# Layer 0's ternary feed-forward weights: loaded behind group 0's operands, summed at the opening's end, cut by VectorE in 12 pieces in groups 1 to 3; the second half of x loaded early

## The chip, the core and the metric

One core of a Trainium2 chip. The metric is the device time of one execution in microseconds (us). Three runs of the kernel before took 1118.72, 1122.21 and 1123.28 us. Engines: PE is TensorE (its weight loads are listed as PEld), DVE is VectorE, ACT is ScalarE, POOL is GpSimd, SP is SyncE. SP, ACT and POOL each issue DMAs on a queue of their own.

## The reference

Two transformer layers with post-layernorm on x of 2 x 1024 x 256, all float32. Layer 0 has causal attention with 16 heads of 16, and a SiLU-gated feed-forward (256 to 1024 to 256) with ternary weights; layer 1 has a masked ALiBi attention and a plain gated feed-forward.

```python
def ternary_quant(w):
    scale = jnp.mean(jnp.abs(w)) + 1e-8
    q = jnp.clip(jnp.round(w / scale), -1.0, 1.0) * scale
    return w + jax.lax.stop_gradient(q - w)
wu, wg, wd = ternary_quant(W_up), ternary_quant(W_gate), ternary_quant(W_down)
hidden = silu(x @ wu.T) * (x @ wg.T)         # layer 0's feed-forward
out = hidden @ wd.T
x = layernorm(x + attention0(x)); x = layernorm(x + out)   # then layer 1
```

Each of the three weights needs the sum of |w| over the whole matrix before any of its elements can be cut to -1, 0 or 1.

## The kernel before

**Stages.** Per layer: an *opening* (q, k, v projections), eight *groups* of attention (4 heads of one batch each), and the feed-forward. This change concerns layer 0's opening and its groups 1 to 3.

**Opening** (`opening_of`, class `Projection`). PE transposes x ("turn", L532, 8 steps of four transposes), multiplies it by the projection weights ("unit", L561, 16 steps of 128 x 512, and "v", L541, 8 steps). Each q or k unit is split into three bfloat16 parts (ACT L408, DVE L491, ACT L432, then DVE L438 in the first half or POOL L445 in the second) that SP stores to DRAM (`send`, L364) and loads again by group (`load`, L602 and L612, twelve DMAs for a group). The first half of the opening handles batch 0; its units 0 to 3 feed groups 0 and 1. When group 0's operands are back, PE and DVE start group 0's 32 *maxima*: a PE score (L964) into one of two PSUM slots, then a DVE row maximum (L871). The second half of the opening (batch 1: 4 turns, 8 units, 4 v steps and a flush) is spread between these maxima by a rule: with n maxima so far, ceil(items x n / 30) items are done. Then DVE splits the maxima ("parts", L884), PE turns them (L1032), DVE copies them ("rows", L894), SP sends them (L698), and PE's first exponent step (L978) waits for that.

**Ternary weights.** The three raw matrices (1 MB each) are loaded by POOL (L766) once x's chunk 1 has landed. ACT sums |w| ("abs", L425, 128 x 2048) before units 2, 4 and v 2. PE adds the three sums over the partitions ("total", L568), DVE makes the scales and thresholds (L499, L503), and two DVE instructions per matrix write the cut weights ("ternary", L506: w below the lower threshold, L509: w above the upper one, minus that). The first matrix is cut before unit 6, the two others after v 3; all of that stands in DVE's queue ahead of the first maximum.

**Other loads.** SP loads x's chunks 0 and 1 at the start and chunks 2 and 3 (L724) behind group 0's operand loads. POOL's loads of identb, tri, keep and bias (L768 to L772) stand behind the raw weights in its queue; DVE's first maximum waits for them.

**Groups** (`plan`). A group is 12 *quads*. In a quad PE makes four exponent inputs (L978, two PSUM banks), ACT exponentiates (L932), POOL masks the diagonal (L804), PE multiplies by v (L1005). Between the exponent steps, PE and DVE work on the maxima of the next group but keep to the two PSUM slots: score k waits for maximum k - 2. So DVE's queue and PE's are bound to each other step by step. SP's loads of later groups wait for the end of a group.

Of the kernel before, what the change touches and what calls it, by code (L numbers as in the profile page):

```python
# [17 lines left out]
ALU = mybir.AluOpType  # L18
# [7 lines left out]
P = 128  # L26
# [22 lines left out]
CUT_QUADS = (6, 8)  # L49
RESIDUAL_GROUP = (1, 3)  # L50
# [74 lines left out]
def plan(layer, group):  # L125
# [10 lines left out]
    for n, (half, kt) in enumerate(quads):  # L136
# [16 lines left out]
        if n == 1 and not last:  # L153
            steps.append(("stage", 0, 1))
        if group <= 2 and layer.index == 1 and n in CUT_QUADS:

            steps.append(("cut", 2 * group + CUT_QUADS.index(n), 0))
# [17 lines left out]
def opening_of(layer, proj):  # L175
# [6 lines left out]
    if layer.index == 0:  # L182

        for j, step in enumerate((("unit", 2), ("unit", 4), ("v", 2))):
            first.insert(first.index(step), ("abs", j))
        at = first.index(("unit", 6))
        first[at:at] = [("total", 0), ("threshold", 0), ("ternary", 0)]
        first += [("ternary", 1), ("ternary", 2)]
# [5 lines left out]
    return out + [("parts", 0, 1), ("rows", 0, 1)]  # L194
# [21 lines left out]
class Projection:  # L216
# [238 lines left out]
    def dve(self, dve, what, k):  # L455
# [48 lines left out]
        elif what == "ternary":  # L504
            dve.wait_ge(self.tern, 3 + 2 * k)
            nc.vector.tensor_scalar(self.below, self.raw[k], self.thr[:, 1, k:k + 1], None, ALU.is_lt  # L506
                                    ).then_inc(self.tern, 1)
            dve.wait_ge(self.tern, 4 + 2 * k)
            nc.vector.scalar_tensor_tensor(out=K.wffn[:, k, 0, :], in0=self.raw[k], scalar=self.thr[:, 0, k:k + 1],  # L509
                                           in1=self.below.bitcast(F32), op0=ALU.is_gt, op1=ALU.subtract  # L510
                                           ).then_inc(self.tern, 1)
# [105 lines left out]
def attend(nc, sem, sb, K, L, dram, prep):  # L617
# [43 lines left out]
    with ExitStack() as st:  # L661
# [28 lines left out]
        def _(sp):  # L690
# [25 lines left out]

            for u in range(4):
                proj.send(sp, u)
            proj.wait_sent(sp, 4)
            operands.load(sp, 0)  # L720
            if i == 0:

                for c in range(NC // 2, NC):
                    sp.dma_start(K.x[:, CT * c:CT * c + CT, :], xv[:, CT * c:CT * c + CT, :]  # L724
                                 ).then_inc(proj.x_loaded[c], 16)
# [31 lines left out]
        def _(pool):  # L757

            if i == 0:
                nc.gpsimd.memset(K.ones[:], 1.0).then_inc(proj.ones_set, 1)  # L760
                nc.gpsimd.memset(K.power[:], -0.5).then_inc(proj.ones_set, 1)

                pool.wait_ge(proj.x_loaded[1], 16)
                for j, wt in enumerate(dram.ffn[0]):
                    wt = wt.rearrange("(k p) n -> p k n", p=P)
                    pool.dma_start(proj.raw[j].rearrange("p (k n) -> p k n", k=wt.shape[1]), wt  # L766
                                   ).then_inc(proj.ffn_loaded, 16)
# [73 lines left out]
            zero = nc.gpsimd.to_reg(0.0) if i == 0 else None  # L841
# [698 lines left out]
```

## Time and profile before

| | us |
|---|---|
| median of three runs (1118.72 to 1123.28) | 1122.21 |
| the profiled execution | 1118.5 |
| its span | 1116.8 |
| PE busy | 996.9 (89%) |
| DVE busy | 704.0 (63%) |
| ACT busy | 600.9 (54%) |
| POOL busy | 341.0 (31%) |

The profiled execution is as short as the shortest of the three. Its stages in layer 0: from 0 to 40.64 us until group 0's first score, to 84.98 us until the first exponent step, group 0 to about 125.5 us, then groups of 33.0 us each. A busy share says which engine has the least room; which wait ends last in a stage has to be read from the stage itself.

### The profile page before, as it was taken

How to read it: one execution, taken by the hardware profiler on the slowest of the kernel's cores; microseconds unless marked ns; L12 is line 12 of the kernel's file. 1: busy time of each engine (PE TensorE's matmuls, PEld its weight loads, DVE VectorE, ACT ScalarE, POOL GpSimd, SP SyncE). 2: the span in 40 equal slices, each digit the busy share in tenths (PEclk: the TensorE clock that was granted, in tenths of full speed). 3: DMA queues.
4: the chain of work that ended last, by engine and by line, in shares of the span. 5: the costliest groups of instructions: out<-in, count | busy, mean ns of one | idle time of the engine just before them, and what ended most of it. 6: DMA issues, size and time to landing. Idle time of an engine off the chain costs nothing. (4 is left out here: it accounts for less than half of the span.)

```text
span 1116.8 us, 17952 instructions
## 1 busy us (share of the span) xinstructions
PE 996.9 (89%) x6546; PEld 519.4 (47%) x6546; DVE 704.0 (63%) x1549; ACT 600.9 (54%) x1184; POOL 341.0 (31%) x405
## 2 busy tenths in 40 slices
PE   7678999999988999665799999999999999899995
PEld 4332333333334888542233343433333344698885
DVE  2877777778725565466878787777777734225322
ACT  4335666676665334241357777777777676423320
POOL 3031322221211444400252543525234251324331
PEclk9898999999999999977889999999999999999998
DMA  7552120111000000042451331303021000000001
GB/s 248 165 170 68 58 58 16 44 58 58 2 2 1 1 1 1 1 164 66 138 171 41 119 121 40 122 1 122 22 101 36 1 1 1 1 1 20 19 1 38
DMA packets 32979, 64.19 MB, mean 57 GB/s; under 512 B 6079, under 2 KB 22351, under 8 KB 30516
## 3 DMA queue, kind: packets, MB, share of 16 engines
q1 hardware_dynamic: 31004, 58.07, 16.7%
q0 software_dynamic: 1072, 3.80, 1.0%
q10 hardware_dynamic: 816, 1.18, 0.3%
q8 instruction: 52, 0.85, 0.3%
q14 instruction: 35, 0.29, 0.1%
HBM read 50.45 MB, written 12.32 MB: 56 GB/s over the span
## 5 line engine op out<-in xcount | busy, mean ns | idle before, releaser
L932 ACT ACTIVATE prob<-ps 128x512 f32<-128x512 f32 (+6 forms) x896 | 442.8, 537 | 214.8 <-PE ps L978 207.1
L978 PE MATMUL ps<-qop,kop 98*128 98x512 bf16 (+15 forms) x1376 | 302.5, 291 | 21.1 <-ACT prob L932 7.6
L964 PE MATMUL ps<-kop,qop 96*128 96x512 bf16 (+3 forms) x896 | 255.5, 358 | 40.7 <-DVE maxes L871 21.1
L978 PEld LDWEIGHTS ps<-qop,kop 107*128 107x128 bf16 (+2 forms) x1376 | 114.4, 98 | 278.1 <-ACT prob L932 200.9
L1005 PE MATMUL ps<-prob,vst 128*32 128x512 f32 (+4 forms) x1792 | 211.2, 543 | 3.9 <-POOL prob L810 2.6
L871 DVE CUSTOM_DVE_ANT_0 sums<-ps,tri 128x128 bf16<-128x128 f32 (+7 forms) x256 | 183.7, 754 | 43.8 <-PE ps L964 42.5
L871 DVE CUSTOM_DVE_ANT_0 sums<-ps,alibi_table 128x960 bf16<-128x960 f32 x128 | 148.0, 1156 | 77.8 <-PE ps L964 63.4
L810 POOL TENSOR_TENSOR prob<-prob,keep 128x384 int32<-128x384 int32 (+2 forms) x144 | 122.8, 854 | 224.7 <-ACT prob L932 222.2
L1364 PE MATMUL ps<-xs,ffn_parts 128*128 128x512 f32 x640 | 150.4, 392 | 4.5 <-DVE hf L1338 2.3
L871 DVE CUSTOM_DVE_ANT_0 tri<-ps,alibi_table 128x960 bf16<-128x960 f32 x128 | 147.5, 1153 | 3.6 <-PE ps L964 3.6
L1364 PEld LDWEIGHTS ps<-xs,ffn_parts 128*128 128x128 f32 x640 | 119.0, 188 | 29.7 <-DVE hf L1338 3.1
L964 PEld LDWEIGHTS ps<-kop,qop 96*128 96x128 bf16 x896 | 78.6, 99 | 111.7 <-DVE maxes L871 56.4
L1286 POOL TENSOR_TENSOR hs<-hf,hs 128x512 fp32r<-128x512 f32 x64 | 82.3, 1290 | 150.2 <-ACT hs L1303 149.7
L804 POOL TENSOR_SCALAR_AFFINE_SELECT prob<-prob 128x512 f32<-128x512 f32 x64 | 40.9, 639 | 205.7 <-ACT prob L932 205.7
L1384 PE MATMUL ps<-ffn_parts,hs 128*128 128x256 f32 x640 | 81.1, 289 | 7.9 <-POOL hs L1286 7.9
L1384 PEld LDWEIGHTS ps<-ffn_parts,hs 128*128 128x128 f32 x640 | 79.9, 197 | 9.7 <-POOL hs L1286 9.5
L1303 ACT CAST hs<-hf 128x512 fp32r<-128x512 f32 x64 | 39.3, 614 | 72.9 <-PE ps L1384 64.5
L1005 PEld LDWEIGHTS ps<-prob,vst 128*32 128x32 f32 x1792 | 35.7, 108 | 50.9 <-issue 35.1
L1338 DVE SCALAR_TENSOR_TENSOR hf<-ps,sg 128x512 f32<-128x512 f32 x32 | 22.0, 690 | 46.5 <-PE ps L1364 46.5
L1310 ACT ACTIVATE sg<-ps 128x512 f32<-128x512 f32 x32 | 19.2, 598 | 53.9 <-PE ps L1364 53.9
L871 DVE DVE_READ_ACCUMULATOR2_ANT maxes<- 128x1 f32 x512 | 42.4, 83 | 0.0
L561 PE MATMUL ps<-prob,wqkv 128*128 128x512 f32 x80 | 39.8, 634 | 1.1 <-DVE staging L491 1.1
(99 smaller groups left out, 682.6 us busy)
## 6 DMA issues: line engine op xcount, KB each, us to landing
alibi_table<-in_table SPq DMA_DIRECT2D x32, 464.0 KB, 5.0
qop<-q_parts SPq DMA_DIRECT2D x96, 128.0 KB, 2.7
kop<-k_parts SPq DMA_DIRECT2D x48, 128.0 KB, 2.6
kop<-k_parts SPq DMA_DIRECT2D x48, 96.0 KB
q_parts<-qop SPq DMA_DIRECT2D x8, 384.0 KB, 2.9
q_parts<-kop SPq DMA_DIRECT2D x8, 384.0 KB, 3.5
x<-in_x SPq DMA_DIRECT2D x4, 512.0 KB, 6.0
out<-x SPq DMA_DIRECT2D x4, 512.0 KB, 3.0
```

The costliest lines, as they stand in the source:

```text
L561: last = nc.tensor.matmul(ps[:, self.bank(what, k), :], w[:, half, m * P:(m + 1) * P], src[:, half, t0:t0 + CH], start=(half == 0), stop=( ...
L804: nc.gpsimd.affine_select(out=cells, in_=cells, pattern=[[0, HG], [1, P]], compare_op=ALU.is_ge, fill=zero, base=0, channel_multiplier=-1) ...
L810: nc.gpsimd.tensor_tensor(bits, bits, keep[0:rows, off:off + b - a].unsqueeze(1) .to_broadcast((rows, MH, b - a)), ALU.mult).then_inc(mask ...
L871: nc.vector.tensor_tensor_reduce(out=sums[k % 2][:, lo:hi], in0=scores, in1=mask, scale=1.0, scalar=LOWEST, op0=ALU.add, op1=ALU.max, accu ...
L932: nc.scalar.activation(prob[0:rows, q % 2, k % HG, lo % CH:lo % CH + hi - lo], ps[0:rows, t_bank(n, k), lo % CH:lo % CH + hi - lo], ACT.Ex ...
L964: last = nc.tensor.matmul(ps[:, S_BANK + 2 * (k % S_SLOTS) + a // CH, a % CH:a % CH + b - a], qop[0:RD, par, h, i0:i0 + P], kop[0:RD, par, ...
L978: return nc.tensor.matmul(ps[0:rows, bank, a % CH:a % CH + b - a], lhs, rhs, start=start, stop=True, skip_group_check=True)
L1005: last = nc.tensor.matmul(ps[32 * h:32 * h + 32, O_BANK, lo % CH:lo % CH + hi - lo], vst[:, par, vt_, h % v_heads, :], prob[:, qd % 2, h, ...
L1286: nc.gpsimd.tensor_tensor(hs[:, e, 1, :], hf[:, u % 2, :], hs[:, e, 0, :].bitcast(F32), ALU.subtract).then_inc(h_lo, 1)
L1303: nc.scalar.copy(hs[:, e, 0, :], hf[:, u % 2, :]).then_inc(h_hi, 1)
L1364: last = nc.tensor.matmul(ps[:, 2 * (u % 2) + which, :], weights[a][:, k, e * P:(e + 1) * P], prep.xs[:, c % 2, b, k, :], start=(n == 0), ...
L1384: last = nc.tensor.matmul(ps[:, 4 + half, (j % 2) * D:(j % 2 + 1) * D], hs[:, e, b, j * P:(j + 1) * P], wdown[a][:, e, :], start=(n == 0), ...
```

## The change

- The raw weights' three loads leave the head of POOL's queue: POOL first waits for group 0's operands (`loaded[0]`) and then issues them. identb, tri, keep and bias are now issued at once, without the wait for x's chunk 1.
- SP issues x's chunks 2 and 3 as soon as chunk 1 has landed, ahead of its first store.
- The three abs steps leave the first half and become the last three items of the second (20 items over 30 maxima instead of 17). Total and threshold follow the last maximum, ahead of "parts".
- Ternary is now twelve steps of 512 columns (two DVE instructions each), in quads 2, 4, 6 and 8 of groups 1, 2 and 3.

```diff
+TERNARY_QUADS = (2, 4, 6, 8)
@@ plan
+        if 1 <= group <= 3 and layer.index == 0 and n in TERNARY_QUADS:
+            steps.append(("ternary", 4 * (group - 1) + TERNARY_QUADS.index(n), 0))
@@ opening_of
-        for j, step in enumerate((("unit", 2), ("unit", 4), ("v", 2))):
-            first.insert(first.index(step), ("abs", j))
-        at = first.index(("unit", 6))
-        first[at:at] = [("total", 0), ("threshold", 0), ("ternary", 0)]
-        first += [("ternary", 1), ("ternary", 2)]
+        behind += [("abs", j) for j in range(3)]
...
-    return out + [("parts", 0, 1), ("rows", 0, 1)]
+    weights = [("total", 0, 0), ("threshold", 0, 0)] if layer.index == 0 else []
+    return out + weights + [("parts", 0, 1), ("rows", 0, 1)]
@@ Projection.dve, "ternary"
+            j, cols = k // 4, slice(k % 4 * CH, (k % 4 + 1) * CH)
...
-            nc.vector.tensor_scalar(self.below, self.raw[k], self.thr[:, 1, k:k + 1], None, ALU.is_lt
+            nc.vector.tensor_scalar(self.below[:, cols], self.raw[j][:, cols], self.thr[:, 1, j:j + 1], None, ALU.is_lt
@@ SP
+                sp.wait_ge(proj.x_loaded[1], 16)
+                for c in range(NC // 2, NC):
+                    sp.dma_start(K.x[:, CT * c:CT * c + CT, :], xv[:, CT * c:CT * c + CT, :]
+                                 ).then_inc(proj.x_loaded[c], 16)
             for u in range(4):
                 proj.send(sp, u)
             proj.wait_sent(sp, 4)
             operands.load(sp, 0)
@@ POOL, at its start
-                pool.wait_ge(proj.x_loaded[1], 16)
-                for j, wt in enumerate(dram.ffn[0]):
...
@@ POOL, ahead of the opening's steps
+                pool.wait_ge(loaded[0], 16 * operands.loads)
+                for j, wt in enumerate(dram.ffn[0]):
...
```

ACT's queue in the first half, around units 2 to 4; `xs0,wsum<-raw` is an abs step. Before:

```order
L394 COPY v_all0<-ps 128x4x64 x2
L425 ACTIVATE xs0,wsum<-raw 128x2048
L408 ACTIVATE kop0<-ps 128x512
L432 CAST qop0<-staging0 128x512
L408 ACTIVATE kop0<-ps 128x512
L432 CAST kop0<-staging0 128x512
```

The same place after the change:

```order
L394 COPY v_all0<-ps 128x4x64 x2
L408 ACTIVATE kop0<-ps 128x512
L432 CAST qop0<-staging0 128x512
L408 ACTIVATE kop0<-ps 128x512
L432 CAST kop0<-staging0 128x512
```

The abs step in front of unit 2 is gone, as are those in front of unit 4 and v 2; all three now follow the last part of unit 15.

PE's queue at the opening's end, from the last unit on (`ps<-kop0,qop0` is a score, 128 to 512 columns a piece; `ps<-wqkv,prob0` the last v). Before:

```order
L561 MATMUL ps<-prob0,wqkv 128x512 x2
L964 MATMUL ps<-kop0,qop0 128x256
L964 MATMUL ps<-kop0,qop0 128x384
L541 MATMUL ps<-wqkv,prob0 128x256 x4
L964 MATMUL ps<-kop0,qop0 128x512 x2
L964 MATMUL ps<-kop0,qop0 128x128
L964 MATMUL ps<-kop0,qop0 128x512
L964 MATMUL ps<-kop0,qop0 128x256
L964 MATMUL ps<-kop0,qop0 128x512
L964 MATMUL ps<-kop0,qop0 128x384
L964 MATMUL ps<-kop0,qop0 128x512 x2
L1032 MATMUL ps<-identb,mpart0 128x128
```

The same engine and place after the change, from the last v on:

```order
L542 MATMUL ps<-wqkv,prob0 128x256 x4
L967 MATMUL ps<-kop0,qop0 128x512 x2
L967 MATMUL ps<-kop0,qop0 128x128
L967 MATMUL ps<-kop0,qop0 128x256
L967 MATMUL ps<-kop0,qop0 128x384
...
L967 MATMUL ps<-kop0,qop0 128x384
L967 MATMUL ps<-kop0,qop0 128x512 x2
L569 MATMUL ps<-wsum,ones 128x3
L1035 MATMUL ps<-identb,mpart0 128x128
```

Behind the last v stood the scores of five maxima (27 to 31); now those of nine (23 to 31) stand there, and the total comes between the last score and the turn of the maxima.

DVE's queue in group 1, quad 4 (`sums,maxes<-ps,tri` is a maximum of so many columns). Before:

```order
L871 ISA sums10,maxes0<-ps,tri 128x1024
L871 ISA maxes0 128x1
L871 ISA sums00,maxes0<-ps,tri 128x128
L871 ISA maxes0 128x1
L871 ISA sums10,maxes0<-ps,tri 128x256
L871 ISA maxes0 128x1
L871 ISA sums00,maxes0<-ps,tri 128x384
```

The same place after the change:

```order
L874 ISA sums10,maxes0<-ps,tri 128x1024
L874 ISA maxes0 128x1
L507 TENSOR_SCALAR xs0<-raw,thr 128x512
L510 SCALAR_TENSOR_TENSOR ffn_parts0<-raw,thr,xs0 128x512
L874 ISA sums00,maxes0<-ps,tri 128x128
L874 ISA maxes0 128x1
L874 ISA sums10,maxes0<-ps,tri 128x256
L874 ISA maxes0 128x1
L874 ISA sums00,maxes0<-ps,tri 128x384
```

One piece (two instructions) now stands between the maxima of 1024 and 128 columns. The other pieces of a group stand between the maxima of 384 and 512 columns (quad 2), 768 and 896 (quad 6), and ahead of "rows" (quad 8).

## Rows read from the trace of the kernel before

**Rows 1.** The page's first part: busy us (share of the span) and instructions.

```profile
PE 996.9 (89%) x6546; PEld 519.4 (47%) x6546; DVE 704.0 (63%) x1549; ACT 600.9 (54%) x1184; POOL 341.0 (31%) x405
```

**Rows 2.** Busy us of each engine by stage, then PE clock, DMA share, GB/s.

```profile
2.00:5.00 3.00, 0.00 (x0) 0.00 (x0) 0.00 (x0) 0.56 (x1) 0.00 (x0) 1.00 0.99 303
5.00:8.00 3.00, 0.88 (x4) 0.91 (x5) 0.00 (x0) 0.00 (x0) 0.00 (x0) 1.00 0.97 327
...
80.00:90.00 10.00, 5.31 (x17) 2.06 (x18) 4.74 (x18) 3.30 (x6) 0.64 (x1) 0.54 0.44 133
...
125.50:158.50 33.00, 30.65 (x202) 10.43 (x203) 24.80 (x72) 22.24 (x51) 8.38 (x13) 1.00 0.17 50
```

**Rows 3.** DMA issues of POOL from 8 to 14 us: KB each, us to landing.

```profile
tri<-in_tri POOLq DMA_DIRECT2D x1, 256.0 KB, 8.8
bias<-in_b_out POOLq DMA_DIRECT2D x2, 128.0 KB, 8.4
```

**Rows 4.** Timeline, opening's first half: start, us, engine, line, operation, idle before.

```profile
7.12 3.65 PE L532 MATMUL ps<-ident,x 128*128 128x128 f32 x16 [7.12 <-DMA x<-in_x]
...
19.86 1.91 ACT L425 ACTIVATE xs<-raw 128x2048 fp32r<-128x2048 f32 x1 [2.27 <-DMA raw<-in_down]
...
23.12 3.70 PE L561 MATMUL ps<-prob,wqkv 128*128 128x512 f32 x8 [1.06 <-DVE staging L491]
...
28.14 0.36 SPq L364 DMA_DIRECT2D k_parts<-kop  x1
...
30.25 0.38 PE L568 MATMUL ps<-wsum,ones 128*128 128x3 f32 x2 [1.71 <-ACT xs L425]
...
30.73 3.73 SPq L602 DMA_DIRECT2D qop<-q_parts  x6
```

**Rows 5.** Timeline, ternary steps and start of the maxima.

```profile
31.14 1.29 DVE L506 TENSOR_SCALAR xs<-raw,thr 128x2048 fp32r<-128x2048 f32 x1
...
32.47 2.35 DVE L509 SCALAR_TENSOR_TENSOR ffn_parts<-raw,thr,xs 128x2048 fp32r<-128x2048 f32 x1
...
40.64 0.26 PE L964 MATMUL ps<-kop,qop 96*128 96x128 bf16 x1 [4.74 <-DMA kop<-k_parts]
...
42.94 1.09 PE L532 MATMUL ps<-ident,x 128*128 128x128 f32 x4 [2.03 <-DMA x<-in_x]
...
44.43 0.28 DVE L871 CUSTOM_DVE_ANT_0 sums<-ps,tri 128x128 bf16<-128x128 f32 x1
```

**Rows 6.** Timeline, opening's second half: first unit, last v, last part, parts, first exponent.

```profile
49.29 1.88 PE L561 MATMUL ps<-prob,wqkv 128*128 128x512 f32 x4
...
74.58 1.89 PE L541 MATMUL ps<-wqkv,prob 128*128 128x256 f32 x8
...
77.04 0.63 ACT L432 CAST kop<-staging 128x512 bf16<-128x512 f32 x1
...
81.24 0.18 DVE L884 CAST mpart<-maxes 128x32 bf16<-128x32 f32 x1
...
84.98 0.59 PE L978 MATMUL ps<-qop,kop 98*128 98x512 bf16 x1 [2.98 <-DMA qop<-mrow]
```

**Rows 7.** Timeline of DVE in group 1, at the four places of the pieces.

```profile
131.87 0.69 DVE L871 CUSTOM_DVE_ANT_0 sums<-ps,tri 128x512 bf16<-128x512 f32 x1 [0.71 <-PE ps L964]
...
136.79 0.28 DVE L871 CUSTOM_DVE_ANT_0 sums<-ps,tri 128x128 bf16<-128x128 f32 x1
...
143.59 1.09 DVE L871 CUSTOM_DVE_ANT_0 sums<-ps,tri 128x896 bf16<-128x896 f32 x1 [0.89 <-PE ps L964]
...
148.99 0.23 DVE L894 COPY mrow<-ps 128x128 bf16<-128x128 bf16 x1 [0.92 <-PE ps L1032]
```

**Rows 8.** Timeline of PE in group 1: scores behind the first two places.

```profile
133.22 0.49 PE L964 MATMUL ps<-kop,qop 96*128 96x512 bf16 x2
...
137.49 0.33 PE L964 MATMUL ps<-kop,qop 96*128 96x384 bf16 x1
```

**Rows 9.** Timeline of POOL in group 1, the mask beside the first piece's place.

```profile
131.16 0.63 POOL L804 TENSOR_SCALAR_AFFINE_SELECT prob<-prob 128x512 f32<-128x512 f32 x1 [1.45 <-ACT prob L932]
```

More of the change, by code:

```diff
@@ L504, in dve @@
         elif what == "ternary":
+            j, cols = k // 4, slice(k % 4 * CH, (k % 4 + 1) * CH)
             dve.wait_ge(self.tern, 3 + 2 * k)
-            nc.vector.tensor_scalar(self.below, self.raw[k], self.thr[:, 1, k:k + 1], None, ALU.is_lt
+            nc.vector.tensor_scalar(self.below[:, cols], self.raw[j][:, cols], self.thr[:, 1, j:j + 1], None, ALU.is_lt
                                     ).then_inc(self.tern, 1)
             dve.wait_ge(self.tern, 4 + 2 * k)
-            nc.vector.scalar_tensor_tensor(out=K.wffn[:, k, 0, :], in0=self.raw[k], scalar=self.thr[:, 0, k:k + 1],
-                                           in1=self.below.bitcast(F32), op0=ALU.is_gt, op1=ALU.subtract
-                                           ).then_inc(self.tern, 1)
+            nc.vector.scalar_tensor_tensor(out=K.wffn[:, j, 0, cols], in0=self.raw[j][:, cols],
+                                           scalar=self.thr[:, 0, j:j + 1], in1=self.below[:, cols].bitcast(F32),
+                                           op0=ALU.is_gt, op1=ALU.subtract).then_inc(self.tern, 1)
     def bank(self, what, k):
@@ L715, in _ @@
             operands.constants(sp, 1)
+            if i == 0:
+                sp.wait_ge(proj.x_loaded[1], 16)
+                for c in range(NC // 2, NC):
+                    sp.dma_start(K.x[:, CT * c:CT * c + CT, :], xv[:, CT * c:CT * c + CT, :]
+                                 ).then_inc(proj.x_loaded[c], 16)
             for u in range(4):
@@ L720, in _ @@
             operands.load(sp, 0)
[L721 to L725, printed above, removed]
             later = len(proj.units) // 2 + 2 + 2 * (1 - i)
@@ L761, in _ @@
                 nc.gpsimd.memset(K.power[:], -0.5).then_inc(proj.ones_set, 1)
-                pool.wait_ge(proj.x_loaded[1], 16)
-                for j, wt in enumerate(dram.ffn[0]):
-                    wt = wt.rearrange("(k p) n -> p k n", p=P)
-                    pool.dma_start(proj.raw[j].rearrange("p (k n) -> p k n", k=wt.shape[1]), wt
-                                   ).then_inc(proj.ffn_loaded, 16)
                 pool.dma_start(K.identb[:], dram.identb).then_inc(K.tri_loaded, 16)
@@ L841, in _ @@
             zero = nc.gpsimd.to_reg(0.0) if i == 0 else None
+            if i == 0:
+                pool.wait_ge(loaded[0], 16 * operands.loads)
+                for j, wt in enumerate(dram.ffn[0]):
+                    wt = wt.rearrange("(k p) n -> p k n", p=P)
+                    pool.dma_start(proj.raw[j].rearrange("p (k n) -> p k n", k=wt.shape[1]), wt
+                                   ).then_inc(proj.ffn_loaded, 16)
             step(-1, opening)
```

## The prediction

> **What bounds the kernel now.** I read the page's first part, then busy time by stage, then the timelines of the opening and of one group, then the DMA issues. PE is busy for 89% of the span [rows 1]; in a group of 33.0 us it has 30.65 us of work and DVE 24.80 [rows 2]. So PE is the clock of groups 1 to 3, and DVE has 8.2 us of room per group, but in small pieces: the two PSUM slots bind the queues, so a DVE instruction in the wrong place reaches PE at the second score behind it. In the opening it is a chain. Its first half starts when x's first chunk lands (PE at 7.12 us) and ends with unit 3's store at 28.14; group 0's operands are asked for at 30.73 [rows 4], and PE's first score starts at 40.64. DVE, still cutting weights, takes the first maximum only at 44.43, and PE's next step waits 2.03 us for x's chunk 2 until 42.94 [rows 5]. From unit 8 at 49.29 to the last v (74.58 plus 1.89, so 76.47) PE is nearly full; then the last maxima run on DVE alone until "parts" at 81.24, and the first exponent step follows at 84.98 [rows 6]. Behind that all is fed by PE, so a gain or loss at 84.98 stays to the end.
>
> **The start.** identb, tri, keep and bias now go out at about 1 us. They stood behind 3 MB of raw weights before. tri and the two bias loads are 512 KB [rows 3], and by their shapes keep (128 x 192 x 4 bytes) is 96 KB and identb 32 KB: 640 KB, or 0.655 MB. From 2 to 8 us the DMA engines are full (shares 0.99 and 0.97) at 303 and 327 GB/s [rows 2], with x and the projection weights, and PE's 7.12 waits for x. If all 640 KB go ahead of x's first chunk that costs 0.655 / 0.327 = 2.0 us; if x's packets go first, nothing. The loads are issued early enough to be in the middle, and their queue is one of three; I take 1.4 us, nearer to the full price because the engines have no free share. PE's work from 7.12 on has no gap before 23.12, so the delay goes straight through.
>
> The Trainium skill says (DMA: Bandwidth & Descriptors, Queues, rings and completion order) that each DMA engine goes round its queues packet by packet. Taken literally POOL's packets would not wait for x's, which speaks for the upper end, 2.0 us; no run here shows the three queues together.
>
> x's chunks 2 and 3 (1 MB) go out when chunk 1 is there, with the raw weights gone from that place: 3.2 us of transfer at 327 GB/s, and SP's next store is far behind. Cost nothing; if that cover were gone, the store would wait some 3 us.
>
> **The first half.** Removed: the wait for the raw weights (2.27 us) and 1.91 us of sum on ACT ahead of unit 2, a second sum of the same length ahead of unit 4, and PE's 1.06 us wait at 23.12 that follows from them [rows 4]. Without them PE reaches unit 4 at 22.1 rather than 23.12, and unit 3's third part follows 4.0 us behind (unit 4 on PE 1.9, ACT's first part 0.6, its second part 0.6, DVE 0.7, and handovers): its store moves from 28.14 to 26.1, a gain of 2.0. With the 1.4 of the start: 27.5, a gain of 0.6. The loads of group 0 keep their issue time (3.73 us for six [rows 4], twelve in all), so the first score moves from 40.64 to 40.0.
>
> **The start of the maxima.** Six ternary instructions leave DVE: 3 x (1.29 + 2.35) = 10.9 us [rows 5]. Most of it lay beside the operand loads; what was on the path is DVE's start at 44.43, now about 40.4. The wait for x goes too: PE's turn 4 starts at 40.25 instead of 42.94. PE's chain, 2.7 us earlier, is what counts, since PE is full until the last v. By the rule of 20 items over 30 maxima unit 8 comes behind seven maxima instead of eight: it starts near 46.6, 2.7 earlier. The last v comes behind maximum 22 instead of 26, three scores fewer in this stretch, some 0.45 us: it ends at 76.47 - 2.7 - 0.45 = 73.3.
>
> **The opening's end, where the gain goes.** Two chains start at that point.
> - DVE: nine maxima are left instead of five. Before, five were left: "parts" came 4.8 us after the last v's end (76.47 to 81.24). The four more have 1024, 128, 256 and 384 columns. By 0.28, 0.69 and 1.09 us for 128, 512 and 896 columns [rows 7] a maximum takes 0.14 us and 0.135 per 128 columns: 1.22 + 0.28 + 0.41 + 0.55 = 2.46, less the ends in which a next one has already begun (I take 0.07 each), 2.2 us. The first waits 0.3 more for its longer score. So they end near 73.3 + 4.8 + 2.2 + 0.3 = 80.6.
> - ACT: the last v's copies and flush took from 76.47 to 77.67 [rows 6], 1.2 us, then three sums of 1.91 plus a read of 0.19 less overlap, with a semaphore between, 2.05 each: 73.3 + 1.2 + 6.15 = 80.65. Behind the third sum come total, scales and thresholds: before, PE's total at 30.25 to the first ternary instruction at 31.14 [rows 4, 5], 0.9 us.
> So "parts" can start at 80.65 + 0.9 = 81.6, against 81.24: 0.35 later. The raw weights, 3 MB issued at 40, need 10 us at that rate and some for the stores beside them, and are there by 53. What is gained in the middle is spent here: the tail is longer because the items were packed tighter, and the sums, which filled holes before, now stand in a row. Bounds of the whole opening: 2.4 us earlier (no delay at the start, the sums hidden) to 2.5 later (2.0 at the start, a copy or a sum late).
>
> **The pieces.** A piece of 512 columns was not run. L509 takes 2.35 us for 2048 columns [rows 5], and DVE's nearest instruction of 512 columns takes 0.69 [rows 7], so 1.08 ns a column and some 0.14 fixed. L506 runs at twice that rate: 1.29 is 2048 x 0.54 ns and 0.18 fixed, and 1.33 from its start to L509's; for 512 columns that is 0.50. A piece is 0.50 + 0.69 = 1.2 us. Bounds: 0.92 (a quarter of 1.33 + 2.35) and 1.38 (both at 0.69). Per group:
> - quad 2: DVE had 0.71 us idle before 131.87 [rows 7]. The 512-column maximum comes 0.5 late and ends at 133.0; PE's score for it runs at 133.22 [rows 8]. Nothing.
> - quad 4: no idle. The maximum of 128 columns moves from 136.79 [rows 7] to 138.0 and ends at 138.2; the second score behind it ran at 137.49 [rows 8] and now runs at 138.25. That costs 0.76 us, behind it every exponent step and value step of the group waits, and nothing gives it back, since the later waits are measured from PE itself. By the bounds 0.5 to 0.95.
> - quad 6: 0.89 us idle before 143.59; quad 8: 0.92 before 148.99 [rows 7]. Each comes 0.3 late. I take that as nothing, since at both places DVE had been waiting for PE and not PE for DVE.
> The three groups run alike (24.80 us of DVE in each), so 3 x 0.8 = 2.4 us, bounds 1.5 and, if no idle time of DVE helps, 12 x 1.2 = 14.4.
>
> **Sum.** 0.4 + 2.4 = 2.8 us later. The profiled execution took 1118.5, so 1121.3 on its own footing. The three timed runs have a median of 1122.21; their mean with the profiled one is 1120.7. I set 2.8 on that mean: 1123.5 us. What a measurement of this kernel can tell from no change is 0.5%, 5.6 us; the forecast is "no change" with a lean to slower.
>
> **The rivals.**
> - *The gain survives and the pieces hide* (27%). The opening's sums do not bind and the small loads slip behind x: 2.4 earlier, the pieces cost 0.4: 2.0 us earlier, 1118.7. For it: 8.2 us of DVE room per group, and ACT has nothing from 77.67 until PE's first exponent step at 84.98 [rows 6]. Against it: the place in quad 4 has no idle time at all.
> - *All of it survives* (6%). DVE's 4.0 us at the first maximum and 2.0 us of the store both reach the end, the tail of nine maxima overlaps, and PE runs less of 80 to 90 us at the low clock (granted 0.54 there [rows 2], 1.2 GHz for most of it): 6 us or a little more, 1114.5.
> - *The pieces stop PE* (12%). One mechanism: each piece holds DVE 1.2 us, and PE, two slots ahead at most, stands as long. 14.4 + 0.4 = 14.8 us, 1135.5. It decides from 0.43 us per piece on (5.2 / 12). For it: PE has only 2.35 us free in 33.0. Against it: three of four places have 0.7 to 0.9 us of idle time.
> - *DVE and POOL block each other* (10%). Beside quad 2's piece POOL masks from 131.16, 0.63 us [rows 9], just when the piece would start. If POOL had to stand until the piece is through (132.36), its mask ends at 133.0 and the value step behind it (132.42) is 0.6 late; three times 1.8 us: 1125.3. No row of before shows such a pair. The Trainium skill (SBUF — State Buffer, the section on the shared port pair) has it as an exclusive lock that a doubled-rate DVE instruction on SBUF or one with two SBUF inputs takes for its whole length.
> - The likeliest, 1123.5, has 45%; its own range is 1118 to 1128.
> The low clock of 80 to 90 us can add or take 1.5 us in any of them, as PE now has fewer full stretches ahead of the first exponent.
>
> **From these numbers.** Faster by over 0.5%: 7% (the second rival and a trace of the first). Slower by over 0.5%: 17% (the third, 12, and 5 from the upper end of the others). Same: 76%. Range for 8 in 10: 1116 to 1130; it leaves out most of the second and third rivals.
>
> **What would show it.** PE's first transposes at 8.5 us, not 7.12 (start). Unit 3's store at 27.5, first score at 40.0. The last v's end at 73.3. The third sum ending at 80.6 with DVE idle before the scales, "parts" at 81.6 and the first exponent at 85.4. Pieces of 1.2 us, a PE wait for DVE of 0.8 us more in quad 4 of groups 1 to 3, those groups 33.8 us long and group 4 33.0. The forecast is wrong if PE starts at 7.1, if ACT's sums find holes between the last units, or if waits for DVE show behind all four places.

## The result: 3.2 us later, within what counts as no change

| | median us | range |
|---|---|---|
| before | 1121.93 | 1118.72 to 1123.83, 11 runs |
| changed | 1125.12 | 1123.78 to 1126.31, 11 runs |
| ratio | 1.0029 | 95% interval 1.0019 to 1.0039 |

The forecast was 1123.5 us. The ratio's interval lies above 1, so the change makes the kernel slower, by 0.3% and less than the 0.5% set as the bound. The profiled execution of the changed kernel took 1125.12 us, with a span of 1123.4. Against the profiled execution of before (span 1116.8) that is 6.6 us, twice the difference of the medians; experiment 12 shows why.

### The profile page after: what moved, and what is told of

It is laid out like the page before. It is cut to its first block and busy times, and to the rows that moved or that the text cites. A ratio compares the mean times of both kernels' runs of the same rounds, so it can differ in the third digit from the quotient of the medians.

```text
span 1123.4 us, 17970 instructions
## 1 busy us (share of the span) xinstructions
PE 1002.8 (89%) x6546; PEld 522.5 (47%) x6546; DVE 708.2 (63%) x1567; ACT 602.1 (54%) x1184; POOL 341.9 (30%) x405
## 3 DMA queue, kind: packets, MB, share of 16 engines
q10 hardware_dynamic: 816, 1.18, 0.3%
## 5 line engine op out<-in xcount | busy, mean ns | idle before, releaser
L874 DVE CUSTOM_DVE_ANT_0 sums<-ps,tri 128x128 bf16<-128x128 f32 (+7 forms) x256 | 183.6, 754 | 43.2 <-PE ps L967 41.8
```

The source lines that it names most:

```text
L874: nc.vector.tensor_tensor_reduce(out=sums[k % 2][:, lo:hi], in0=scores, in1=mask, scale=1.0, scalar=LOWEST, op0=ALU.add, op1=ALU.max, accu ...
```

## The profile after

The page's first part, which answers to [rows 1]:

```profile
PE 1002.8 (89%) x6546; PEld 522.5 (47%) x6546; DVE 708.2 (63%) x1567; ACT 602.1 (54%) x1184; POOL 341.9 (30%) x405
```

PE's busy time grew by 5.9 us with the same 6546 instructions: the same work, more of it at the low clock. Busy time by stage (us of the stretch, then PE, PEld, DVE, ACT, POOL, clock, DMA share, GB/s), the start, the opening's end, group 1 and group 2, answers to [rows 2]:

```profile
2.00:5.00 3.00, 0.00 (x0) 0.00 (x0) 0.00 (x0) 0.57 (x1) 3.00 (x7) 1.00 0.89 308
5.00:8.00 3.00, 0.10 (x1) 0.13 (x2) 0.00 (x0) 0.00 (x0) 2.13 (x1) 1.00 1.07 371
...
77.00:91.00 14.00, 8.99 (x27) 3.15 (x27) 8.34 (x25) 7.19 (x11) 0.64 (x1) 0.51 0.40 131
125.80:161.20 35.40, 32.49 (x202) 10.77 (x201) 29.48 (x80) 22.38 (x51) 8.65 (x13) 0.95 0.15 47
161.30:195.00 33.70, 30.62 (x202) 10.28 (x201) 29.36 (x80) 22.35 (x51) 8.66 (x13) 1.00 0.14 48
```

DVE has some 4.7 us more work in a group, as it should with four pieces. Group 1 also shows 1.9 us more PE time than group 2 at a clock of 0.95.

The timeline of the first half (answers to [rows 4]):

```profile
7.91 1.94 PE L533 MATMUL ps<-ident,x 128*128 128x128 f32 x8 [7.91 <-DMA x<-in_x]
...
11.74 1.97 PE L533 MATMUL ps<-ident,x 128*128 128x128 f32 x8 [1.89 <-DMA x<-in_x]
...
13.50 4.80 PE L562 MATMUL ps<-prob,wqkv 128*128 128x512 f32 x8
...
28.88 0.36 SPq L364 DMA_DIRECT2D k_parts<-kop  x1
...
31.48 3.73 SPq L603 DMA_DIRECT2D qop<-q_parts  x6
...
41.27 0.27 PE L967 MATMUL ps<-kop,qop 96*128 96x128 bf16 x1 [5.77 <-DMA kop<-k_parts]
```

The first unit in the profile of before:

```profile
10.56 4.61 PE L561 MATMUL ps<-prob,wqkv 128*128 128x512 f32 x8
```

Sixteen transposes stood together at 7.12 before; now they are eight and eight, with 1.89 us between, in which PE waits for x's chunk 1. The first unit begins at 13.50 instead of 10.56. From there PE has no gap; unit 3 is stored at 28.88, and the first score comes at 41.27 instead of 40.64 [rows 5].

The opening's second half and its end (answers to [rows 6]): last v, first sum, third sum, total, the last maximum's end, scales, parts, first exponent.

```profile
71.31 1.89 PE L542 MATMUL ps<-wqkv,prob 128*128 128x256 f32 x8
...
74.29 1.92 ACT L425 ACTIVATE xs<-raw 128x2048 fp32r<-128x2048 f32 x1
...
78.49 1.91 ACT L425 ACTIVATE xs<-raw 128x2048 fp32r<-128x2048 f32 x1
...
80.54 0.59 PE L569 MATMUL ps<-wsum,ones 128*128 128x3 f32 x2 [0.93 <-ACT xs L425]
...
81.17 0.16 DVE L499 TENSOR_SCALAR scales<-ps 128x3 f32<-128x3 f32 x1 [0.26 <-PE ps L569]
...
81.51 0.17 DVE L887 CAST mpart<-maxes 128x32 bf16<-128x32 f32 x1
```

The last v ends at 73.2, 3.3 us earlier than before, and parts still come 0.27 us later. DVE waited only 0.26 us for the total, so sums and maxima end together.

Group 1, quads 2 and 4 (answers to [rows 7 to 9]), DVE, POOL and PE:

```profile
131.33 0.48 DVE L507 TENSOR_SCALAR xs<-raw,thr 128x512 fp32r<-128x512 f32 x1
131.41 0.89 POOL L800 TENSOR_SCALAR_AFFINE_SELECT prob<-prob 128x512 f32<-128x512 f32 x1 [1.45 <-ACT prob L935]
...
131.85 1.00 DVE L510 SCALAR_TENSOR_TENSOR ffn_parts<-raw,thr,xs 128x512 fp32r<-128x512 f32 x1
...
132.67 0.64 PE L1008 MATMUL ps<-prob,vst 128*32 128x256 f32 x8
...
137.16 0.48 DVE L507 TENSOR_SCALAR xs<-raw,thr 128x512 fp32r<-128x512 f32 x1
...
137.67 0.75 DVE L510 SCALAR_TENSOR_TENSOR ffn_parts<-raw,thr,xs 128x512 fp32r<-128x512 f32 x1
138.34 0.28 DVE L874 CUSTOM_DVE_ANT_0 sums<-ps,tri 128x128 bf16<-128x128 f32 x1
...
138.69 0.44 PE L967 MATMUL ps<-kop,qop 96*128 96x384 bf16 x1 [0.67 <-ACT prob L935]
...
139.48 1.94 PE L1008 MATMUL ps<-prob,vst 128*32 128x512 f32 x8
```

At 137.16 POOL is idle and a piece takes 0.48 and 0.75 us. At 131.33 POOL's mask runs beside it: the piece's second half takes 1.00 and the mask 0.89 instead of 0.63. The 128-column maximum of quad 4 comes at 138.34 (136.79 before), and PE's score of 384 columns at 138.69 (137.49 before). The wait of 0.67 us in front of this score is put down to ACT in its row; the maximum that frees its slot ends at 138.62, so it is DVE that ends last. Then the value step at 139.48 takes 1.94 us; its like of 128 x 512 takes 1.06 elsewhere. The clock says why (same columns as the stages):

```profile
139.22:142.63 3.41, 3.41 (x15) 1.25 (x15) 0.70 (x3) 0.60 (x1) 0.00 (x0) 0.56 0.00 0
...
361.10:367.90 6.80, 5.56 (x15) 4.30 (x16) 1.78 (x4) 2.07 (x3) 0.00 (x0) 0.53 0.01 4
```

The granted clock is half, the lower of its two levels (1.2 GHz), for 3.41 us from 138.79 on, right behind the pause in quad 4, and again for 6.83 us from 360.66 on, where the feed-forward begins. The two windows shown begin 0.4 us late and so take in a little of the full clock.

The groups' starts (SP's first load of each) are 125.81, 161.24, 195.11, 228.97 and 261.98. The first two after the change, and before it:

```profile
125.81 3.67 SPq L603 DMA_DIRECT2D qop<-q_parts  x6
...
161.24 3.66 SPq L603 DMA_DIRECT2D qop<-q_parts  x6
```

```profile
125.56 3.67 SPq L602 DMA_DIRECT2D qop<-q_parts  x6
...
158.57 3.66 SPq L602 DMA_DIRECT2D qop<-q_parts  x6
```

So groups 1 to 4 take 35.43, 33.87, 33.86 and 33.01 us, where all took 33.01 before: +2.42, +0.86, +0.85.

| where | against the profiled before |
|---|---|
| start, to the first score | +0.63 |
| first score to the maxima's rows sent (41.64 then, 41.28 now) | -0.36 |
| groups 1 to 3 | +4.13 |
| start of the feed-forward, low clock | +2.3 |

The last row is read from SP's queue: the maxima's rows at 285.67 go 4.38 us later than before, the loads for layer 1 at 481.65 go 6.7 us later.

## Experiments

The theory at the outset: the small loads cost the start 3 us or more, quad 4's piece costs PE 0.8 us a group and brings a stretch at the low clock, and the sums bind the opening's end. The rivals: the loads' order does not matter, the loss is in the feed-forward or comes from group 1 alone, and the sums lie beside other work. Each ratio is to runs of the kernel before taken beside it. Two versions are compared by their ratios; 0.001 of a ratio is 1.1 us.

**1. The small loads late.** The changed kernel with identb, tri, keep and bias behind x's chunk 1:

```diff
+                pool.wait_ge(proj.x_loaded[1], 16)
                 pool.dma_start(K.identb[:], dram.identb).then_inc(K.tri_loaded, 16)
```

> The changed kernel, with identb, tri, keep and bias (640 KB) again issued only when x's chunk 1 has landed. Theory: these loads are what delays x at the start, chunk 1 above all. Then PE starts at 7.1 us instead of 7.91, has no wait for chunk 1 (1.89 us in the changed kernel), reaches its first unit at 10.6 instead of 13.50; unit 3's store goes from 28.88 to about 26.1 and all that follows is 2.5 to 2.9 us earlier: 1122.4 us. Rival: the opening's end is set by the row of sums on ACT and the tail of maxima, which do not move with the start: 1125 us, as the changed kernel.

Measured: 1119.52 us, ratio 0.9973 (0.9962 to 0.9984). PE's first steps and unit 3's store:

```profile
7.15 3.64 PE L533 MATMUL ps<-ident,x 128*128 128x128 f32 x16 [7.15 <-DMA x<-in_x]
...
10.59 4.08 PE L562 MATMUL ps<-prob,wqkv 128*128 128x512 f32 x8
...
25.26 0.36 SPq L364 DMA_DIRECT2D k_parts<-kop  x1
...
78.74 1.18 SPq L699 DMA_DIRECT2D qop<-mrow  x2
```

The transposes stand together again, the first unit starts 2.9 us earlier than in the changed kernel, the store comes 3.6 us earlier, and the maxima's rows are sent at 78.74 instead of 82.55. That the store gains 0.7 more than the first unit's start is not the order of the loads: the first unit itself took 4.08 us and not 4.80, and over the six profiles with the small loads late (experiments 1, 6 and 8 to 11) it took 3.60 to 4.80 with nothing changed at the start. Over all profiles the store stands at 24.56 to 26.08 us (mean 25.5) with these loads late, and at 27.89 to 29.42 (mean 28.8) with them early (the changed kernel and experiments 2, 3, 5 and 7). So the order costs 3.3 us there, for loads whose first reader runs at 41 us. The time fell by more than the 2.5 to 2.9 us expected: 6.3 us by the ratios, 4.3 by the spans of the two profiled executions. The difference of the two was not traced.

**2. Other quads.**

```diff
-TERNARY_QUADS = (2, 4, 6, 8)
+TERNARY_QUADS = (2, 6, 8, 9)
```

> The changed kernel, with the piece of quad 4 moved to quad 9 in each of groups 1 to 3, where DVE had 1.24 us of idle time before the maximum of 768 columns. DVE's work is the same. Theory: the place in quad 4, which has no idle time, is all of the pieces' cost (2.4 + 0.86 + 0.86 us in groups 1 to 3). Then the three groups take 33.0 to 33.1 us each and the time is 1121.0 us. Rival: it is DVE's added work of 1.2 us per piece that costs, wherever it stands: 1125 us, the wait only moves to quad 9.

Measured: 1125.56, ratio 1.0029 (1.0016 to 1.0042). No gain. Groups 1 to 3 take 33.75, 33.76 and 35.00 us. Quad 9 costs nearly what quad 4 did:

```profile
151.06 0.64 POOL L800 TENSOR_SCALAR_AFFINE_SELECT prob<-prob 128x512 f32<-128x512 f32 x1 [1.93 <-ACT prob L935]
...
151.08 0.90 DVE L507 TENSOR_SCALAR xs<-raw,thr 128x512 fp32r<-128x512 f32 x1
...
153.70 0.60 PE L967 MATMUL ps<-kop,qop 96*128 96x512 bf16 x2 [0.93 <-DVE maxes L874]
```

POOL's mask began 0.02 us ahead and the piece's first half took 0.90 us instead of 0.48. PE's wait was 0.29 us in that place in the changed kernel. The stretch of 3.41 us at the low clock is now in group 3, at 223.48; PE's waits there are 1.09 us ahead of 221.20 and 0.38 ahead of 223.36.

**3. The same in group 1 only.** Quad 4's piece goes to quad 9 in group 1; groups 2 and 3 keep quad 4.

```diff
-TERNARY_QUADS = (2, 4, 6, 8)
+TERNARY_QUADS = ((2, 6, 8, 9), (2, 4, 6, 8), (2, 4, 6, 8))
...
```

> The changed kernel, with the piece of quad 4 moved to quad 9 in group 1 alone. Group 1 lost 2.4 us, groups 2 and 3 0.86 each, with the same instructions. Theory: PE's pause behind group 1's piece made the chip grant the low clock (0.5) for 3.4 us there, which costs 1.6 us beside the 0.86 of the pause. Then moving this piece alone gives back 2.4 us: 1122.7, group 1 at 33.0 and full clock, groups 2 and 3 still 33.9. Rival: the low clock in group 1 comes at that moment of the program whatever DVE does: only 0.86 us comes back, 1124.2, and the value step of quad 4 still takes 1.9 us.

Measured: 1125.17, ratio 1.0020 (1.0012 to 1.0029). Groups 1 to 3: 33.76, 35.25, 33.86 us. Neither theory: the stretch is not tied to group 1. It moved to group 2, at 172.98, again right behind quad 4.

**4. The pieces alone.** The kernel before with loads, sums and thresholds where they were, and only the pieces in groups 1 to 3.

```diff
-        first[at:at] = [("total", 0), ("threshold", 0), ("ternary", 0)]
-        first += [("ternary", 1), ("ternary", 2)]
+        first[at:at] = [("total", 0), ("threshold", 0)]
...
```

> The kernel before with one part of the change alone: the ternary steps are twelve pieces in quads 2, 4, 6 and 8 of groups 1 to 3; loads, sums, total and thresholds stand where they stood before. Theory: PE's chain in the second half starts with x's chunk 2 at 42.94 us and not with DVE's first maximum at 44.43, so taking 10.9 us of cutting off DVE gives at most 0.5 to 1 us in the opening; the pieces cost 2.6 (0.86 a group) to 4.2 us (with a low clock in group 1): 1124 to 1125.5 us against 1121.9 before. Rival: DVE's late first maximum was what held the opening, so that 3.4 us come back and cover the pieces: 1121 us or less.

Measured: 1125.53, ratio 1.0024 (1.0011 to 1.0036). Groups 1 to 3: 35.27, 33.86, 33.85 us, 3.95 us in all. So the pieces alone bring the loss, and the rest of the change gives and takes about the same. Taking 10.9 us of cutting away from DVE in the opening shows no gain: rows are sent at 82.97, between the two profiles of before (82.28, and 84.26 in experiment 12), and PE still waits for x's chunk 2:

```profile
43.59 1.09 PE L535 MATMUL ps<-ident,x 128*128 128x128 f32 x4 [2.88 <-DMA x<-in_x]
```

**5. The sums spread.** They follow v 5, v 6 and the flush.

```diff
-        behind += [("abs", j) for j in range(3)]
+        for j, step in enumerate((("v", 5), ("v", 6), ("flush", 0))):
+            behind.insert(behind.index(step) + 1, ("abs", j))
```

> The changed kernel, with the three sums on ACT moved from the end of the opening to behind v 5, v 6 and the flush. The 20 items keep their pace over the maxima, so PE's last v comes behind maximum 25 instead of 22 and fewer maxima are left behind it. In the changed kernel the last v ended at 73.2 us, DVE's last maximum at 80.9, the third sum at 80.5, and the maxima were split at 81.5. Theory: the tail of nine maxima and the row of sums hold back what PE gained. Then the tail is some 2 us shorter, the split comes at 79.4 and the time falls by 2: 1123.5 us against about 1126 for the changed kernel beside a kernel before of 1122.8. Rival: the sums, put between the units, hold up ACT's part of the units and by that PE, and the gain is 0.5 us or less.

Measured: 1125.8, ratio 1.0041 (1.0025 to 1.0057). Nothing was gained. From the first score to the sending of rows it takes 41.70 us, against 41.28 in the changed kernel. In front of a unit's parts a sum delays DVE and with it PE: the last v begins at 74.98 instead of 71.31, and DVE is done with the maxima at 81.96, long after the third sum (77.96 plus 1.92).

**6. Three edits together.** The small loads late, pieces in quads 5 and 6 of groups 1 to 6, and sums behind v 4, v 5 and v 6.

> The changed kernel with all three corrections: small loads behind x's chunk 1, pieces in quads 5 and 6 of groups 1 to 6, and the sums behind v 4, v 5 and v 6. Theory: they add up, since each acts on another stretch: 5.6 us (the small loads, measured) + 4.1 (pieces) + 2 (sums) less than the changed kernel: 1114.5 us against 1122.8 for the kernel before, a ratio of 0.993. Rival: the first sum has to wait for the raw weights, which land only near 52 us, and holds up ACT, so that the sums' part is lost or turns into a loss: 1116.5 to 1118.

Measured: 1117.87, ratio 0.9967 (0.9955 to 0.9978). The rival's number came: the sums' part is missing. Rows are sent at 79.73, 1.0 us later than in experiment 1, but 0.8 of that stands already at unit 3's store (26.08 against 25.26). From the first score to the rows it is 41.24 us against 41.09 in experiment 1. So spread or in a row the sums cost the same within 0.2 us, and moving them gained nothing here. The rival's reason, a first sum that waits for the raw weights, is not needed for this.

**7. The pieces where DVE has room and POOL is idle.**

```diff
-TERNARY_QUADS = (2, 4, 6, 8)
+TERNARY_QUADS = (5, 6)
-        if 1 <= group <= 3 and layer.index == 0 and n in TERNARY_QUADS:
+        if 1 <= group <= 6 and layer.index == 0 and n in TERNARY_QUADS:
...
```

> The changed kernel, with the twelve pieces in quads 5 and 6 of groups 1 to 6, two a group, where DVE had 1.34 us (ahead of the reciprocal) and 0.89 us of idle time and POOL masks nothing. DVE's work is the same as in the changed kernel. Theory: a piece costs PE only what it exceeds DVE's idle time ahead of the second score behind it, and what POOL's mask beside it adds (L510 took 1.00 and 1.17 us instead of 0.75 there, L507 0.90 instead of 0.48 in quad 9). Then all groups take 33.0 us, no low clock comes in groups 1 to 3, and the time is 4.1 us below the changed kernel: 1121.9 against 1126 by the same footing, 1122.8 for the kernel before. Rival: any twelve pieces cost 2 to 4 us, as the moves to quad 9 did: 1125.

Measured: 1120.36, ratio 0.9993 (0.9982 to 1.0005), so 4 us less than the changed kernel by the ratios. Groups 1 to 4 take 33.01 us each and have full clock. The second halves of all twelve pieces, by tile (count, then min, median and max in ns), run undisturbed beside POOL's longest idle time of a group:

```profile
L510 DVE SCALAR_TENSOR_TENSOR ffn_parts<-raw,thr,xs x12: 750/752/752, 137.7 to 307.0; 128x512 fp32r<-128x512 f32 x12
```

The mask that ends that idle time, from the timeline of group 1 (the pieces stand at 137.17 and 141.45):

```profile
147.34 0.63 POOL L800 TENSOR_SCALAR_AFFINE_SELECT prob<-prob 128x512 f32<-128x512 f32 x1 [12.24 <-ACT prob L935]
```

**8. x's second half late again**, on top of experiment 1: SP loads chunks 2 and 3 behind group 0's operands, as before.

```diff
             proj.wait_sent(sp, 4)
             operands.load(sp, 0)
+            if i == 0:
+                for c in range(NC // 2, NC):
+                    sp.dma_start(K.x[:, CT * c:CT * c + CT, :], xv[:, CT * c:CT * c + CT, :]
...
```

> The kernel with the small loads late (1119.5 us), with x's chunks 2 and 3 again issued behind group 0's operand loads, as before the change. Theory: PE's fifth turn then waits for chunk 2, as in the kernel before (2.03 us at 42.94): PE's chain in the second half starts 2 us or more later, and some of it comes back, since the tail on DVE is not longer: 1121 to 1121.7 us. Rival: the end of the opening is set by the raw weights and the sums and not by x: no difference, 1119.5.

Measured: 1123.89, ratio 1.0020 (1.0009 to 1.0032), 5 us slower than experiment 1. PE waits 2.47 us for chunk 2 at 40.13, and rows are sent at 81.50 instead of 78.74: 2.8 us, in which a longer stretch at the low clock is contained (10.24 us from 35.58 instead of 6.83). The two spans differ by 3.4 us; where the rest of the 5 lies was not traced. Unit 3's store stays at 25.29, so the early issue of chunks 2 and 3 has no share in the late start of the changed kernel.

**9. Experiments 1 and 7 together.**

> The changed kernel with the small loads behind x's chunk 1 and the pieces in quads 5 and 6 of groups 1 to 6; the sums stay behind the last v. Theory: the two gains are at different places and add up. Opening as with the small loads late alone (the maxima's rows sent at 78.7 us), groups 1 to 4 of 33.0 us each without a stretch at the low clock; 3.2 us for the first and 4.0 us for the second against the changed kernel: 1118.0 us beside a kernel before of 1122.2, ratio 0.9945 or better. Rival: the stretch at the low clock that leaves the groups comes back elsewhere, and the gain is that of the version with spread sums: ratio 0.9965 to 0.9975.

Measured: 1117.12, ratio 0.9956 (0.9942 to 0.9970). In the profile both gains are there: rows sent at 77.88, and groups 1 to 4 of 33.0 us at full clock. The ratios of experiments 1 and 7 would add up to 0.9937. The interval found ends just above that, at 0.9942, and also reaches into the rival's 0.9965 to 0.9975, so the time alone does not settle whether all of both gains arrives. This version beats both kernels: 0.44% under before and 0.73% under the changed one by the ratios.

**10. The pace of 17 items.** As 9, but the sums are no items of the pace; they stand behind the last maximum.

```diff
-        behind += [("abs", j) for j in range(3)]
-    weights = [("total", 0, 0), ("threshold", 0, 0)] if layer.index == 0 else []
+    weights = [("abs", j, 0) for j in range(3)] + [("total", 0, 0), ("threshold", 0, 0)] if layer.index == 0 else []
```

> As the version before, but the three sums are no items of the second half: its 17 items go over 30 maxima as in the kernel before, and the sums stand behind the last maximum in ACT's order. Theory (the sums on ACT bind as soon as DVE's tail is shorter): the last v ends 0.5 to 1.0 us later, DVE has only five maxima behind it and is done some 2 us earlier, the sums end 7.3 us behind the last v's end, total, scales and parts follow: rows sent at 79.3 to 79.8 us instead of 78.7, 0.5 to 1.0 us slower than the version before. Rival: DVE's tail bound the end, and with five maxima behind the last v rows are sent at 76.5 to 77: 2 us faster.

Measured: 1120.39, ratio 0.9976 (0.9963 to 0.9989), some 2 us slower than 9. The direction is the theory's, the size two to four times the expected. Three of its twelve executions took 1115.9 us at a mean granted clock of 0.967, as fast as 9's best; the other nine took 1119.9 to 1121.6 at 0.963. So how much of the loss shows depends on the clock of the execution. The opening of the profile, one of the nine, shows the pace itself: the last v starts 31.96 us behind the first score instead of 29.78, and rows are sent 43.20 us behind it instead of 41.02. DVE then stands idle for the sums:

```profile
80.06 0.16 DVE L499 TENSOR_SCALAR scales<-ps 128x3 f32<-128x3 f32 x1 [3.24 <-PE ps L569]
```

**11. The same pace, sums of 8 columns.**

```diff
-            nc.scalar.activation(self.below, self.raw[k], ACT.Abs, accum_out=self.wsum[:, k:k + 1]
+            nc.scalar.activation(self.below[:, 0:8], self.raw[k][:, 0:8], ACT.Abs, accum_out=self.wsum[:, k:k + 1]
```

> As the pace of 17 items, but each sum takes 8 columns of 2048 (left out: the rest of the sums, so the thresholds are other numbers, at the same cost). It takes away the cost of the sums alone. Theory: behind the last v there are then five maxima on DVE as in the kernel before, 4.8 us, so rows are sent near 76.0 us, 3.5 us earlier than with the whole sums and 2.7 us earlier than in the version with 20 items. Rival (the sums lie beside other work, the opening's end is set by maxima and scores): no more than 0.5 us earlier than the same pace with whole sums.

Measured: 1117.5, ratio 0.9959 (0.9946 to 0.9972), 2.9 us faster than 10, but level with 9. Parts come 5.0 us behind the last v's end, against 8.3 in both 9 and 10, so the sums hold the end by 3.3 us at this pace. From first score to rows sent it takes 39.8 us, 43.2 with whole sums and 41.0 in version 9. So for the opening even free sums at this pace would give only 1.2 us over version 9, not 2.7, since the slower pace costs a part. The profiles lose this again: the first score came 1.0 us later (37.83 against 36.86) with the same code at the start, and group 0 takes 44.76 us here and 43.09 in version 9. The stages right behind the sending of rows, version 9 and then this one:

```profile
77.88:85.52 7.64, 4.95 (x16) 1.92 (x17) 2.87 (x11) 3.31 (x6) 0.65 (x1) 0.51 0.38 120
```

```profile
77.63:90.93 13.30, 10.60 (x36) 3.44 (x36) 6.88 (x21) 5.28 (x11) 1.84 (x3) 0.50 0.50 142
```

In both the low clock lasts 13.65 us. In version 9 it began at 71.72, during the maxima, where PE mostly waits; here at 77.26, and nearly all of it falls on group 0. Rows sent to group 1's start, beside the time at the low clock in it, in six executions:

| | low clock, us | to group 1, us |
|---|---|---|
| 9 | 7.50 | 43.09 |
| before, second profile | 7.95 | 43.09 |
| changed | 8.45 | 43.26 |
| before | 8.82 | 43.28 |
| 11 | 13.28 | 44.76 |
| 10 | 13.45 | 44.84 |

Some 5.8 us more at the low clock cost 1.7 us.

**12. The kernel before, profiled again.**

> The kernel before, unchanged, profiled once more. Its profiled execution (1118.5 us) was at the short end of its runs, and it had no stretch at the low clock in layer 0's feed-forward, while the profiles of the changed kernel and of all experiments have one of 6.83 us there. Theory: that stretch belongs to the ordinary execution of this kernel too, and only the first profile lacked it; this profile then shows it (granted clock 0.5 for 6.83 us near 358 us) and a span of 1118 to 1121 us, with groups 1 to 4 of 33.0 us as before. Rival: the change brings the stretch; then this profile has full clock from 92 us to the feed-forward's end, as the first.

Measured: 1122.96 us, span 1121.2, just above the range expected, and the stretch at the feed-forward is there (third row). So is one that nobody expected, of 3.41 us from 23.94 on (first row):

```profile
24.10:27.50 3.40, 3.40 (x6) 1.39 (x5) 1.44 (x4) 3.13 (x5) 0.00 (x0) 0.52 0.69 231
...
126.00:159.00 33.00, 30.66 (x201) 10.43 (x201) 24.80 (x72) 22.24 (x51) 8.38 (x13) 1.00 0.17 50
358.60:365.40 6.80, 5.66 (x15) 4.32 (x16) 1.78 (x5) 1.97 (x3) 0.00 (x0) 0.51 0.01 2
```

The same two stretches of the first profile of before have full clock:

```profile
24.10:27.50 3.40, 3.40 (x11) 1.88 (x10) 1.44 (x4) 3.40 (x7) 0.00 (x0) 1.00 0.69 231
...
358.60:365.40 6.80, 6.79 (x34) 5.69 (x35) 3.42 (x6) 4.18 (x6) 1.29 (x1) 1.00 0.01 2
```

Two executions of the same code differ by 4.4 us of span: the second is 2.0 us later at the sent rows (82.28 and 84.26), 0.2 shorter in group 0 and 2.6 longer in the feed-forward. The second is the more ordinary one. Of 75 executions of before that ran beside the experiments two have the first profile's mean granted clock of 0.969, and take 1118.1 us; 22 have 0.966 or 0.967, and take 1119.3 to 1121.8; 51 have less, and take 1121.9 to 1125.3. Against the second profile the changed kernel comes out at 1123.4 - 1121.2 = 2.2 us: 1.7 earlier in the opening, 4.1 later in the groups. That is close to the 3.2 us of the medians. Beside this execution the opening has a gain: PE's wait ahead of unit 4 is gone (1.06 us in one profile, 2.15 in the other), and none of the eleven profiles of kernels whose sums were moved shows a stretch at 24 us. Two of the three profiles with the sums in their old place do (this one and experiment 4).

## Why the prediction was right, and where its terms were not

- **Start (+1.4, bounds 0 to 2.0).** Mis-sized, and outside its own bounds: 2.9 us at the first unit (13.50 against 10.56). The step took the small loads as bytes that go ahead of x's *first* chunk. They fell upon the second: PE started only 0.8 late, then waited 1.89. The small loads' data moved beside chunk 1; chunk 1 was ready about 11.7, though the step's bytes at 327 GB/s are worth 2.0 us. Experiment 1 shows this order to be the cause. That the delay is larger than the bytes' 2.0 us is measured and not explained. The rule cited for the upper end (the Trainium skill, DMA: Bandwidth & Descriptors, Queues, rings and completion order) pointed the right way: by the trace x did not go first, its two chunks took a median of 8.2 us to land instead of 6.2. It does not give more than the bytes' 2.0 us either.
- **First half (store at 27.5, first score 40.0).** 28.88 and 41.27. The gain that it worked out, 2.0 us between first unit and store, was 2.2 (17.58 us before, 15.38 now). The whole miss is that of the start.
- **Second half (turn 4 at 40.25, last v's end 73.3).** Turn 4 came at 41.40, the end at 73.2. The end is right by two misses that cancel: turn 4 was 1.15 us late, and from there to the last v's end PE took 31.8 us and not the 33.05 of the working. The term too small there is that of the closer pace, 0.45 us: experiments 9 and 10, which differ in the pace and in the sums that follow it, have the last v 29.78 and 31.96 us behind the first score, 2.2 us apart.
- **Opening's end (sums done 80.65, maxima 80.6, parts 81.6, exponent 85.4).** 80.49, 80.9, 81.51, 85.25. The working holds to 0.3 us. Experiment 11 shows that the sums are a bound there once DVE's tail is shorter, 10 that a slower pace makes it worse, 5 and 6 that sums between the units delay PE's last v instead (it starts 33.35 and 33.88 us behind the first score, against 30.04 in the changed kernel) and gain nothing.
- **Quad 4 (0.76 a group).** Right: groups 2 and 3 are 0.86 longer, with 0.1 of it there before quad 4's piece (which starts 11.35 us into the group, where the maximum of before started at 11.23). A piece takes 1.18 us from its start to the next maximum (137.16 to 138.34), as the 1.2 said. Experiment 7 takes the pieces to quads 5 and 6, and 0.86 becomes 0.
- **Three groups alike, 2.4 in all.** Wrong in size: 4.1. The failed step is that the three groups run alike: one of the three has 3.41 us at the low clock, which costs 1.2 to 1.6 us beside its like. The working held no clock term for the groups. It was group 1 in the changed kernel and in experiments 4, 5 and 8, group 2 in 1 and 3, group 3 in 2, and none in the five kernels whose pieces are in quads 5 and 6 (6, 7, 9 to 11) or in either profile of before. So it comes with PE's pause at quads 4 or 9. That the pause brings it is what the placement shows, over fourteen profiles of one execution each; why it takes one group and not each was not settled.
- **DVE and POOL block each other.** Instructions of the two engines do lengthen each other, both ways. The Trainium skill (SBUF — State Buffer, SBUF: two separate sides) has the shared port pair as an exclusive lock, in which the later of the two fully blocks; this trace agrees in kind, with lengthenings of 0.25 to 0.42 us where the two lay 0.40 to 0.62 us beside each other. The price at quad 2 was not 0.6: the mask took 0.26 us longer, and the value step came at 132.67, as late behind the group's start as before (132.42 less 125.56, 132.67 less 125.81). In quad 9 of experiment 2 PE's wait grew by 0.64 us; how much of that is the piece's own length and how much the 0.42 us that the mask added was not separated.
- **Pieces stop PE.** Refuted: four pieces a group would give 4.8 us, and it was 0.86.
- **The gain survives and the pieces hide.** It failed at both conditions: the small loads did not slip behind x, and the pieces did not hide: 0.86 us in the two groups without a stretch at the low clock. The argument against it, the place in quad 4, was the right one.
- **All of it survives.** It failed at the opening's end, where the working had the gain spent, and first at the start.
- **The sum.** 2.8 us predicted, 3.2 measured. The groups cost 1.7 more than predicted, and beside an ordinary execution the opening gained 1.7 us instead of losing 0.4. So the closeness is in part luck: two misses cancel. To set the sum on the mean of the runs and not on the short profile was right by experiment 12: on the profile's own footing it would have said 1121.3. That mean was 1120.7, and the eleven runs of before have 1121.93, which is 1.2 of the 1.6 us by which the forecast of 1123.5 was low.

## What to carry to other kernels

Place a load by its first reader: 640 KB that were needed at 41 us and asked for at 1 us cost 3.3 us of the opening's first half, because they shared the DMA engines with x's chunk 1, for which PE's first steps wait. Put an extra piece of DVE work where DVE has idle time, the next consumer has slack and POOL is quiet; two quads of such room were worth 4 us over four quads chosen evenly. Profile the kernel before twice: two executions of it, with other stretches at the low clock, differed by 4.4 us of span, more than the change did. And measure a stage from its own start: one end of the opening that seemed 1.0 us late in experiment 6 had been 0.8 late before the edit's place was reached.

## What was not expected of the hardware

- POOL's small loads, issued from 1.36 us on, landed 5.8 to 6.7 us after their issue (median by load), while x's two chunks needed a median of 8.2 us instead of 6.2. PE's first unit then began 2.9 us late, more than the 2.0 us that the bytes are worth.
- POOL's 128 x 512 mask of 0.63 us took 0.89 beside a piece; a piece's first half of 0.48 took 0.90 and its second of 0.75 took 1.00 to 1.17 beside a mask.
- A pause of 0.67 us in an otherwise full group was followed by 3.41 us at half clock, and the next two groups with the same pause (0.68 us in group 2) had none.
- The same code showed either no low clock or 6.83 us of it at the feed-forward's start, worth 2.6 us (2.3 in the changed kernel).
- The same first unit took 3.60 to 4.80 us in six executions with the same start.
